# A 15-tap causal filter shared out between VectorE and TensorE, in a layer with a blockwise triangular solve

### What is the reference?

```python
B, L, D, H = 8, 64, 512, 4          # 4 heads of 128 channels
FIR_S, FIR_M, FIR_L = 3, 15, 63
v_direct = silu_conv(hidden @ Wv.T) # [8, 64, 4, 128]
def _fir(x, filt):                  # causal, one filter for each channel
    y = conv_general_dilated(xf, filt.reshape(h * d, 1, K), (1,), [(K - 1, 0)], feature_group_count=h * d)
delta_out = delta_rule_chunkwise(q, k, v_direct, beta)   # triangular solve T = (I - A)^-1
local_s, local_m, local_l = _fir(v_direct, fir_s), _fir(v_direct, fir_m), _fir(v_direct, fir_l)
o = probs[..., 0:1] * local_s + probs[..., 1:2] * local_m + probs[..., 2:3] * local_l \
    + probs[..., 3:4] * delta_out + probs[..., 4:5] * v_direct
```

### What was edited?

The 15-tap filter of heads 2 and 3 goes from VectorE to TensorE: `medium_rounds(h)` makes four rounds of four matmuls from the same stack of shifted copies into bank 6, behind the last 63-tap rounds of head 2 (step 4 of the first pair's levels) and of head 3 (step 9). ScalarE copies bank 6 to the branch plane. VectorE's list has 42 taps (12 of the 3-tap filter, 30 of the 15-tap filter of heads 0 and 1): 24 ahead of the levels as before, and 18 in them. Each head's filter load holds 20 blocks of diagonals where it held 16, and the first transfer of the expert weights also waits for the new rounds.

```diff
--- before.py
+++ after.py
@@ -28,7 +28,10 @@
 STK = 4
 FW = -(-KL // STK)
 CG = P // STK
-FIRN = STK * FW * CG
+FM = -(-KM // STK)
+FIRN = STK * (FW + FM) * CG
+VH = 2
+TAPS = KS * H + KM * VH
 LEVELS = (2, 4, 8, 16, 32)
 NPROB = 5
 
@@ -168,7 +171,7 @@
         def yg(i):
             return hTe[i // FC][:, i % FC, :]
 
-        firw = [flat[:, FIRN * i:FIRN * (i + 1)].rearrange("p (g m n) -> p g m n", g=STK, m=FW) for i in range(2)]
+        firw = [flat[:, FIRN * i:FIRN * (i + 1)].rearrange("p (g m n) -> p g m n", g=STK, m=FW + FM) for i in range(2)]
         eflat = early[:, :, :].rearrange("p i n -> p (i n)")
         stack_f = [eflat[:, 2048 * i:2048 * (i + 1)].rearrange("p (g n) -> p g n", g=STK) for i in range(2)]
         stacked = [v.rearrange("p g (b l) -> p g b l", b=B) for v in stack_f]
@@ -243,7 +246,7 @@
                  "xr_hi", "xr_lo", "sel_ready", "pos_done", "expert_ready", "slot_ready",
                  "prod_ready", "sd_done", "xg_done", "xg_hi", "xg_lo", "x3_done", "rows_stored",
                  "hr_done", "hT_hi", "hT_lo", "ye_done", "y_kept", "acc_done", "c0_ready", "identr_ready",
-                 "rs_ready", "pv_done", "o_kept", "ct_lo", "fir_taps", "fir_done", "fir_kept", "stack_ready")
+                 "rs_ready", "pv_done", "o_kept", "ct_lo", "fir_taps", "fir_done", "fir_kept", "med_done", "med_kept", "stack_ready")
         S = {n: sem(n) for n in names}
         for_count = {}
 
@@ -331,6 +334,7 @@
             build_stack(3)
             load_firw(3)
             sp.wait_ge(S["fir_done"], H)
+            sp.wait_ge(S["med_done"], H - VH)
             sp.wait_ge(S["sumsq_done"], 2 * H)
 
             def load_shared(which, e):
@@ -596,6 +600,18 @@
                         last = pe.matmul(d, firw[h % 2][:, g, m, :], v, start=(m == 0), stop=(m == FW - 1))
                     if m == FW - 1:
                         last.then_inc(S["fir_done"], 1)
+
+            def medium_rounds(h):
+
+                pe.wait_ge(S["at_ready"], H)
+                if h > VH:
+                    pe.wait_ge(S["med_kept"], h - VH)
+                for m in range(FM):
+                    for g in range(STK):
+                        d = by_batch(bank[6][CG * g:CG * (g + 1), :])[:, :, STK * m:L]
+                        v = stacked[h % 2][:, g, :, 0:L - STK * m]
+                        last = pe.matmul(d, firw[h % 2][:, g, FW + m, :], v, start=(m == 0), stop=(m == FM - 1))
+                last.then_inc(S["med_done"], 1)
 
             pe.wait_ge(S["conv_done"], 3 * H)
             fir_rounds(0, 0, FW)
@@ -716,7 +732,10 @@
 
             def between_first(step):
 
-                fir_rounds(2 + step // NLV, FW * (step % NLV) // NLV, FW * (step % NLV + 1) // NLV)
+                h, s = 2 + step // NLV, step % NLV
+                fir_rounds(h, FW * s // NLV, FW * (s + 1) // NLV)
+                if s == NLV - 1:
+                    medium_rounds(h)
 
             def between_second(step):
 
@@ -980,6 +999,11 @@
                 act.wait_ge(S["fir_done"], h + 1)
                 act.activation(branch[2][:, h], bank[7][:, :], ACT.Copy).then_inc(S["fir_kept"], 1)
 
+            def keep_medium(h):
+
+                act.wait_ge(S["med_done"], h - VH + 1)
+                act.activation(branch[1][:, h], bank[6][:, :], ACT.Copy).then_inc(S["med_kept"], 1)
+
             act.wait_ge(S["xT_done"], 2 * NT)
             keep_fir(0)
             act.wait_ge(S["ct_done"], 1)
@@ -1017,6 +1041,7 @@
                         act.activation(yy[:, h], bank[hh][:, 0:NT * L], ACT.Copy).then_inc(S["yl_ready"], 1)
                     if pair == 0 and l == NLV // 2:
                         keep_fir(2)
+                        keep_medium(2)
                     if pair == 1 and l == 0:
                         keep_solved(0, 6)
                         keep_solved(1, 6)
@@ -1027,6 +1052,7 @@
                         squares(1)
                 if pair == 0:
                     keep_fir(3)
+                    keep_medium(3)
             keep_solved(2, 4)
             keep_solved(3, 5)
             squares(2)
@@ -1274,13 +1300,14 @@
 
                 for n in range(lo, hi):
                     medium, n0, off, taps = (0, 0, 0, KS) if n < KS * H else (1, KS * H, KS, KM)
-                    lag, h = (n - n0) // H, n % H
+                    heads = VH if medium else H
+                    lag, h = (n - n0) // heads, (n - n0) % heads
                     w = C_FIR + h * (KS + KM) + off + taps - 1 - lag
                     if n == 0:
                         dve.wait_ge(S["xT_done"], 2 * NT)
                         dve.wait_ge(S["silu_done"], H)
                     if lag:
-                        dve.wait_ge(S["fir_taps"], n - H + 1)
+                        dve.wait_ge(S["fir_taps"], n - heads + 1)
                         ins = lagged(branch[medium][:, h], vP[:, h], cols[:, w:w + 1], lag)
                     else:
                         ins = dve.tensor_scalar(branch[medium][:, h], vP[:, h], cols[:, w:w + 1], None, ALU.mult)
@@ -1372,19 +1399,21 @@
                     dve.tensor_tensor(tm[:, h], tm[:, h], bank[2 + hh][:, NT * L:], ALU.subtract).then_inc(S["t_upd"], 1)
                 dve.tensor_tensor(tt[:, h], tt[:, h], bank[2 + hh][:, 0:NT * L], ALU.subtract).then_inc(S["tt_upd"], 1)
 
-            first, taps = 6 * H, (KS + KM - 6) * H
+            first, taps = 6 * H, TAPS - 6 * H
             for n in range(2 * NLV):
                 if n in (0, NLV - 1):
                     clear_heads(2 + (n > 0))
                 fir_taps(first + taps * n // (2 * NLV), first + taps * (n + 1) // (2 * NLV))
                 update(0, n // 2, n % 2)
-            dve.wait_ge(S["fir_taps"], (KS + KM) * H)
+            dve.wait_ge(S["fir_taps"], TAPS)
 
             def weigh(step):
 
                 for k in (2 * step, 2 * step + 1):
                     h = k // 4
                     dst = (branch[0], branch[1], branch[2], vP)[k % 4][:, h]
+                    if k % 4 == 1 and h >= VH:
+                        dve.wait_ge(S["med_kept"], h - VH + 1)
                     if k % 4 == 2:
                         dve.wait_ge(S["fir_kept"], h + 1)
                     dve.wait_ge(S["bc_done"], k + 1)
@@ -1616,11 +1645,15 @@
     by_tile = ctx.reshape(NT, PAIR, TK // P, P, D).transpose(0, 3, 1, 2, 4).reshape(NT, P, -1)
     byT = ctx.transpose(0, 2, 1).reshape(NT, PAIR, DC, P, TK).transpose(0, 3, 1, 2, 4).reshape(NT, P, -1)
     fir = np.concatenate([a["L0_attn_fir_s"], a["L0_attn_fir_m"]], axis=2).transpose(1, 0, 2)
-    firw = np.zeros((H, STK, CG, STK, FW, CG), np.float32)
+    firw = np.zeros((H, STK, CG, STK, FW + FM, CG), np.float32)
     f = a["L0_attn_fir_l"].reshape(H, STK, CG, KL)
     for lag in range(KL):
         for c in range(CG):
             firw[:, lag % STK, c, :, lag // STK, c] = f[:, :, c, KL - 1 - lag]
+    f = a["L0_attn_fir_m"].reshape(H, STK, CG, KM)
+    for lag in range(KM):
+        for c in range(CG):
+            firw[:, lag % STK, c, :, FW + lag // STK, c] = f[:, :, c, KM - 1 - lag]
     conv = np.stack([a[f"L0_attn_conv_{s}"].reshape(H, P, KC) for s in "vkq"]).transpose(2, 0, 1, 3)
     wgate = np.concatenate([a["L0_attn_gate_w"].reshape(H * NPROB, D), a["L0_attn_Wb"]]).T
     cols = np.concatenate([conv.reshape(P, -1), fir.reshape(P, -1), a["L0_attn_norm_w"].reshape(P, 1),
```

### What does the profiler show before the change?

One profiled execution on the slowest core, in us unless ns is written; L12 is line 12 of the kernel. 1 busy time (PEld: TensorE's weight loads), 2 busy tenths in 40 slices (PEclk: granted clock), 3 DMA queues, 4 the chain that ended last, 5 costly groups with the idle time before them and its releaser, 6 DMA issues.

```text
span 506.5 us, 8106 instructions
## 1 busy us (share of the span) xinstructions
PE 438.8 (87%) x3156; PEld 302.7 (60%) x3156; DVE 316.7 (63%) x591; ACT 160.6 (32%) x202; POOL 68.0 (13%) x71
## 2 busy tenths in 40 slices
PE   1997997999968979999999499999988999999820
PEld 1962333455554566668895298885437788888710
DVE  5442135366973999996748974514117999999613
ACT  1002111235630010112315050113018778788400
POOL 2000000000004580003551100410000000000042
PEclk9999999799978887999959759999999999999975
DMA  8999909533040514009100200482019999998035
GB/s 325 427 430 424 391 1 327 171 87 79 1 166 14 154 29 141 3 3 371 48 1 0 85 0 1 141 292 108 0 54 390 405 392 368 410 402 334 21 110 180
DMA packets 17344, 92.29 MB, mean 182 GB/s; under 512 B 2736, under 2 KB 4400, under 8 KB 10160
## 3 DMA queue, kind: packets, MB, share of 16 engines
q1 hardware_dynamic: 14304, 78.47, 40.5%
q10 hardware_dynamic: 1728, 9.18, 5.2%
q0 software_dynamic: 1280, 4.20, 2.6%
HBM read 81.62 MB, written 12.32 MB: 185 GB/s over the span
## 4 chain that ended last, share of the span: by engine, by line
PE 74%; DVE 17%; issue 3%; DMA 2%; POOL 1%; ACT 1%; POOLq 0%; SPq 0%; ACTq 0%; DVEq 0%
PE bank L788 32%; PE bank L628 8%; PE bank L569 5%; PE bank L596 5%; PE bank L473 3%; PE bank L503 3%; PE bank L524 3%; DVE part L1271 3%; PE bank L483 3%; DVE ring L1271 3%; PE bank L612 1%; PE bank L758 1%; PE bank L776 1%; PE bank L459 1%; DVE x L1437 1%
## 5 line engine op out<-in xcount | busy, mean ns | idle before, releaser
L569 PE MATMUL bank<-xnT,ring 128*128 128x512 f32 x96 | 45.0, 622 | 0.7 <-ACT xnT L910 0.7
L1271 DVE SCALAR_TENSOR_TENSOR part<-ring,cols,part 128x504 f32<-128x504 f32 (+13 forms) x64 | 44.0, 758 | 0.1
L628 PEld LDWEIGHTS bank<-ring 64*64 64x64 f32 x960 | 36.1, 149 | 9.9 <-issue 9.1
L628 PE MATMUL bank<-ring 64*64 64x64 f32 (+1 forms) x960 | 40.4, 241 | 1.7 <-issue 1.6
L1271 DVE SCALAR_TENSOR_TENSOR ring<-bank,cols,ring 128x504 f32<-128x504 f32 (+2 forms) x36 | 26.4, 734 | 16.6 <-ACT ring L956 15.7
L596 PE MATMUL bank<-early,ring 128*32 128x512 f32 (+15 forms) x512 | 34.3, 415 | 0.0
L401 POOL TENSOR_TENSOR small<-small 128x1 f32<-128x1 f32 (+1 forms) x13 | 12.1, 928 | 161.5 <-DVE small L1158 95.1
L569 PEld LDWEIGHTS bank<-xnT,ring 128*128 128x128 f32 x96 | 18.5, 199 | 22.0 <-issue 20.9
L459 PE MATMUL bank<-consts,part 128*128 128x128 f32 x48 | 11.5, 395 | 20.6 <-DVE part L1164 13.7
L1054 ACT ACTIVATE rows<-bank 128x512 f32<-128x512 f32 x19 | 11.4, 598 | 45.9 <-PE bank L788 41.0
L596 PEld LDWEIGHTS bank<-early,ring 128*32 128x32 f32 x512 | 14.2, 113 | 15.8 <-issue 12.1
(11 more groups left out here) (216 smaller groups left out, 913.7 us busy)
## 6 DMA issues: line engine op xcount, KB each, us to landing
early<-wffn_in SPq DMA_DIRECT2D x21, 1024.0 KB, 8.1
ring<-ctxT_in SPq DMA_DIRECT2D x4, 2048.0 KB, 27.5
ring<-ctx_in SPq DMA_DIRECT2D x4, 2048.0 KB, 32.0
raw1b<-wffn_in SPq DMA_DIRECT2D x6, 1024.0 KB, 10.2
raw3b<-wffn_in SPq DMA_DIRECT2D x6, 1024.0 KB, 7.0
raw2b<-wffn_in SPq DMA_DIRECT2D x6, 1024.0 KB, 8.4
ring<-firw_in SPq DMA_DIRECT2D x4, 1024.0 KB, 5.1
xs<-zeros_in ACTq DMA_DIRECT2D x1, 3840.0 KB, 15.2
```

The source lines that it names most:

```text
L569: last = pe.matmul(bank[5 + g % 3][:, :], wqkv[:, j, c, h * P:(h + 1) * P], xnT[:, c, :], start=(c == 0), stop=(c == DC - 1))
L628: last = pe.matmul(dst[s, d], left[s, L * t:L * (t + 1)], right(s, t), start=True, stop=True)
L1271: return dve.scalar_tensor_tensor(out=d, in0=s, scalar=w, in1=d, op0=ALU.mult, op1=ALU.add)
```

### How long did it take before?

| | |
|---|---|
| median of 3 runs | 509.81 us (509.57 to 512.87) |
| profiled execution, its own time | 508.37 us |
| its span | 506.5 us |
| PE busy | 438.8 us (87%) |
| PEld busy | 302.7 us (60%) |
| DVE busy | 316.7 us (63%) |
| ACT busy | 160.6 us (32%) |
| chain that ended last | PE 74%, DVE 17%, issue 3% |
| 63-tap rounds, L596 | 34.3 us busy in the whole span |
| mean granted TensorE clock | 0.924 |

### Did it help?

The edit cost 1.5% of the run time.

The changed kernel takes 515.73 us (median of 6 runs, 515.04 to 517.66) against 509.62 us before. The ratio is 1.0148, 95% interval 1.0115 to 1.0182; the quotient of the two medians is 1.0120. The changed kernel is slower by 1.2 to 1.5%. The profiled execution took 515.04 us, its span is 513.1 us. Runs more than 1.5% above the fastest run of the same kernel beside them are left out of the ratios; of the kernel before these were 8 of the 26 runs made beside the experiments, at a mean granted clock of 0.905 to 0.914.

What follows compares the result with a forecast made beforehand. The prediction took TensorE to pace the first pair's levels, slightly longer than VectorE. From 509.8 us it took 1.7 of waits, added 6.8 of rounds and 0.3 of tap order: 515.2 us, between 509.5 and 518.5.

Steps and rivals of the forecast that it cites:

- The two engines are nearly balanced, TensorE slightly the longer: First pair's solve levels, 195 to 231 us: TensorE holds almost all the stage, waits for VectorE come to about 1.7 us.
- the copies: First pair's levels: ScalarE's two more copies fit beside TensorE's new rounds, with no time added.
- The strongest way to the other side: Levels: VectorE's 34 us of unbroken work really pace the stage; relieved of 19 us, time 505 us; no separate chance given.
- The rounds: Levels: four new filter rounds for each of two heads add 3.6 + 3.2 = 6.8 us, all on TensorE's path.
- The waits given back: Levels: of the 19 us taken from VectorE only the 1.7 us of TensorE's waits for it lie on the path.
- The order of the early taps: Ahead of the levels: last two taps before the transposes +0.4 us, eight before the masks -0.1, together +0.3 us.
- Nothing comes back later: Second pair's stage: it has no waits for the taps, so no time is won or lost there.

### Why the kernel got slower, and where the prediction was right and wrong

**The main cause.** TensorE, not VectorE, sets the pace in the first pair's levels, and the change puts 6.2 us of filter rounds on it (3.12 us for each of two heads) while only 1.8 us come back: 1.6 of waits for VectorE that are gone, and 0.26 since the first filter rounds of the stage ran at full clock in the profile after (2.62 us for 2.88). The levels went from 32.5 to 36.9 us. Both parts were measured by themselves: with VectorE's 30 taps taken away and no rounds added, the levels took 31.1 us; with the rounds added and all taps kept, 37.9 us; with the rounds made twice, 43.1 us, again 6.2 more. The rest of the measured 6.1 us, about 2 us, lies outside the levels and is not shown to come from the change. It goes with TensorE's granted clock, a mean of 0.916 in the changed kernel's runs against 0.922 in 18 runs of the kernel before (0.918 over all 26). At equal clock, an estimate from a line through the 18 runs, the changed kernel came out 4.2 and, in a second set of runs, 5.3 us above the kernel before.

**"The two engines are nearly balanced, TensorE slightly the longer": right.** VectorE's timeline had no idle time at all in this stage before, which looks like a bottleneck. The chain of waits gave the stage to TensorE all the same, with about 1.7 us of waits for VectorE. Taking away 30 taps, predicted as 19 us and measured as 18 us of VectorE's work, with nothing added shortened the stage by 1.4 us. In that run ScalarE's copies came onto the chain at the stage's end, where the changed kernel has the second head's rounds; without that 0.4 us it would have been 1.8, of which 0.26 is the clock of the first rounds. With the rounds there, the copies fitted beside them, as predicted.

**The strongest way to the other side, that TensorE's modelled spans hide VectorE's pace: refuted.** It wanted the levels to close up by more than the rounds cost, so far below 30 us with the taps gone and no rounds added; they took 31.1. The Trainium skill, "Perfetto Trace Analysis", section "Tensor Engine Instruction (MATMUL, LD_WEIGHTS)", says that the profiler estimates the end of a TensorE instruction from its size and doesn't observe it. The doubt was fair by that. Here the estimate was good enough: making both heads' rounds of 3.12 us a second time added 6.22 us to the measured stage (43.11 - 36.89), and 6.3 us to the time at equal clock.

**The rounds, predicted 6.8 us: right in kind, 0.6 us too large.** The first three rounds of a head had been read as 2.88 us, but the first 0.6 us of that row were at half clock (granted 0.50 up to 197 us, 1.00 from there). At full clock the first three rounds of that head took 2.62 us after, which is 0.26 of the miss. The other 0.3: the new rounds follow directly on filter rounds, and four of them took 3.12 us, where 2.62 or 2.55 for three that follow the levels' products and 0.69 for the fourth make 3.3 or 3.2. Why they are cheaper there was not tested.

**The waits given back, predicted 1.7 us: right, 1.6 measured.** In the chain after, no wait for VectorE is left between the levels. VectorE waits there itself, up to 3.54 us ahead of an update.

**The order of the early taps, predicted +0.3 us: the larger part was right, the sum is not to be seen.** The last two taps before the transposes took 1.39 us where the plain products had taken 0.87, +0.5 for the predicted +0.4. Yet the stage began 0.2 us earlier than before. TensorE ran at half clock in another place (170 to 180 us, where it had been at full clock before), and VectorE waited 1.95 us for it there, after 0.22 before. In exchange the products after 190 us ran at full clock, and the eight taps ahead of the masks took 7.71 us and not 9.11, which is 1.4 less for the predicted 0.1. A second profile of the same changed kernel began its stage 1.4 us later than the first, so 0.3 us can't be told from the scatter here.

**"Nothing comes back later": right for the second pair's stage, but the end of the kernel lost 2.4 us in the profiled run.** From the stage's end to the start of the experts both kernels took 70.3 us. Behind that 2.4 us were lost, with two stretches at half clock, 1.17 and 1.53 us longer, where before had full clock. The forecast had no term for the clock, and no run shows that the change brings these stretches. The total of 515.2 us lies close to the measured 515.7, and that closeness is in part luck: the rounds and the early part were put 1.1 us too high, and the clock's 2.4 us were missing.

**What stays open.** Why the clock differs, and whether the change has a part in it. The rounds added with all taps kept ran at 0.925, the taps gone with no rounds at 0.923, the changed kernel at 0.916 in ten runs (0.912 to 0.918), while the 26 runs of the kernel before lay between 0.905 and 0.937, and these means all lie within that. The late stretches at half clock, between 320 and 330 and between 380 and 400 us, stood in the profiles of all kernels in which VectorE was relieved and TensorE had rounds, and in no other. Yet they don't decide the time behind the levels, where all these kernels have the same work: it was 277.7 us before, 280.0 and 283.0 in two profiles of the changed kernel, and 277.1, the shortest, with the rounds made twice, where the late stretches stood too and less half clock came ahead of them (1.00 and 0.83 granted from 250 to 270 us, for 0.75 and 0.74 before). The early order of the taps was tried as a cause and was not it: two kernels with the same lists up to the levels (the rounds added with all taps kept, and the change with the early taps of before) had their half clock in different places there, 180 to 200 and 170 to 180 us. One profile for most kernels, two for the changed one, is too little to tell a cause from the scatter.

### What carries over to other kernels?

An engine without any idle time is not yet the one that sets the pace. Count the waits for it in the chain of the stage: here that sum, 1.7 of 32.5 us, was what relieving it gave. Work moved to the engine on the chain cost its full length here, so taking 18 us from VectorE for 6 us more on TensorE was a loss; with one head moved instead of two the levels were still 1.3 us longer than before. Read the price of the moved work from rows at full clock, and where it can be had from rows with the same kind of work ahead of them.

### What did the runs show of the hardware?

Small differences in TensorE's mean clock were worth as much as the change: 4.7 us for 0.01, by a line through 18 runs of the kernel before, and its 26 runs lay between 0.905 and 0.937. A difference of 1% between such kernels is safe only when the stage that was touched shows it too.

VectorE's multiply-adds slowed beside GpSimd. In the levels before, five of them took 3.22 us together; the eight ahead of the masks took 9.11 us from 180.07 us on. GpSimd was at work beside them till 188.65 us, as this line of the timeline before shows:

```profile
171.31 17.34 POOL L410 TENSOR_TENSOR ring<-ring,consts 128x256 f32<-128x256 f32 x19 [1.13 <-DVE ring L1345]
```

After, the eight taps began at 182.15 us, 2.1 us later, GpSimd's line ended 0.6 us earlier, at 188.09 us, and they took 7.71 us. The change comes inside the row. Of its last three taps the one that began beside GpSimd took 1179 ns, and the two that began behind GpSimd's end took 700 ns each (shortest, median and longest, in ns), with the granted TensorE clock at 1.00 throughout:

```profile
171.69 16.40 POOL L414 TENSOR_TENSOR ring<-ring,consts 128x256 f32<-128x256 f32 x19 [1.13 <-DVE ring L1372]
...
L1297 DVE SCALAR_TENSOR_TENSOR part<-ring,cols,part x3: 700/700/1179, 187.4 to 189.2; 128x472 f32<-128x472 f32 x2, 128x480 f32<-128x480 f32 x1
```

The Trainium skill, "Perfetto Trace Analysis", section "Optimizing Scalar/DVE Operations", says that GpSimd and VectorE share an SBUF read port, so that moving operations between them may not help. The traces agree, with 1.18 us against 0.70 for a tap; no run here took GpSimd's products away.
